# Attention output formed already transposed from a normalised P, on four array positions

## What was changed

P is normalised before it is transposed: the row sums and their reciprocals are formed after the exponential, and GpSimd multiplies P by them (`p_norm`). `attend` takes V as the stationary operand (64 keys by 64 channels) and the transposed P as the moving one (32 queries), so that O comes out with its channels on the partitions; heads c and c+4 lie one above the other there, on partitions 0 to 63 and 64 to 127, and Wo's rows are loaded in that order. `turn_o` and `o_norm` are gone, and ScalarE copies O from the scores' bank instead of the transposes' bank. The orders of the parts on all engines and of the banks' users are new; the residual and the layer norm of the feed-forward block come a step later. Left out of the diff: the order of the DMA queue, the first load of Wo, and one wait of the feed-forward block.

```diff
...
-        PJ = [("vev0", 1), ("vev1", 1), ("sin_q0", 0), ("sin_q1", 0), ("sin_k0", 0), ("sin_k1", 0)]
-        TB = [("evO0", 2), ("evP1", 2), ("ev_q0", 1), ("evO1", 2),
-              ("ev_q1", 1), ("ev_k0", 1), ("ev_k1", 1), ("evP0", 1)]
-        SB = [("sub1", 2), ("on1", 2), ("sub0", 1), ("on0", 1)]
-        F6 = [("gat1", 3), ("res", 2), ("add2", 3)]
-        F7 = [("gat0", 3), ("gat2", 3), ("cen", 2), ("fsd", 2), ("norm", 2)]
+        PJ = [("sin_k1", 1), ("vev0", 1), ("vev1", 1), ("sin_q0", 0), ("sin_q1", 0), ("sin_k0", 0)]
+        TB = [("evP0", 2), ("evP1", 2), ("ev_q0", 1), ("ev_q1", 1), ("ev_k0", 1), ("ev_k1", 1)]
+        SB = [("sub1", 2), ("evO0", 2), ("evO1", 2), ("sub0", 1)]
+        F6 = [("add2", 4), ("gat1", 3), ("res", 2)]
...
@@ -385,11 +387,19 @@
                         sp.wait_ge(S["sin_" + f], BATCH * (layer - 1))
                 sp.dma_start(tab_t[layer % 2][:, :], tables[:, 512 * layer:512 * layer + 512]).then_inc(S["tab_in"], 16)
 
+            def wo_rows(layer):
+
+                for v in range(2):
+                    for g in range(2):
+                        a = INNER + 512 * g
+                        sp.dma_start(wo_t[64 * g:64 * g + 64, 512 * v:512 * v + 512],
+                                     w_att[layer, 64 * v:64 * v + 64, a:a + 512]).then_inc(S["wo_in"], 16)
+
             def next_wo(layer):
 
                 sp.wait_ge(S["yp0"], BATCH * layer)
                 sp.wait_ge(S["yp1"], BATCH * layer)
-                sp.dma_start(wo_t[:, :], w_att[layer, :, INNER:2 * INNER]).then_inc(S["wo_in"], 16)
+                wo_rows(layer)
 
             def next_w1(layer):
 
...
@@ -653,7 +663,7 @@
 
             def turn_p(u, t):
 
-                pe.wait_ge(S["exp"], 2 * u.n + t + 1)
+                pe.wait_ge(S["pn"], 2 * u.n + t + 1)
                 vacated(pe, u, TB, f"evP{t}")
                 for c in range(PAIRS):
                     i = pe.transpose(t_ps[:, 128 * c:128 * c + 128], pr[t][:, 128 * c:128 * c + 128], ident)
@@ -664,31 +674,25 @@
                 pe.wait_ge(S[f"evP{t}"], u.n + 1)
                 if t == 0:
                     pe.wait_ge(S[f"v_in{u.slot}"], 256 * u.twos + 256)
-                vacated(pe, u, SB, f"on{t}")
-                for c in range(PAIRS):
+                vacated(pe, u, SB, f"evO{t}")
+                for c in range(PAIRS // 2):
                     for w in range(4):
                         for v in range(2):
-                            p = slice(64 * v, 64 * v + 64)
-                            a = 512 * v + 64 * c
-                            i = pe.matmul(s_ps[32 * w:32 * w + 32, a:a + 64], pt[t][p, c, 32 * w:32 * w + 32],
-                                          vw[u.slot][p, 4 * t + w, 64 * c:64 * c + 64], start=True, stop=True,
-                                          skip_group_check=True)
+                            for g in range(2):
+                                p = slice(64 * v, 64 * v + 64)
+                                a = 64 * (c + 4 * g)
+                                o = 512 * v + 128 * c + 32 * w
+                                i = pe.matmul(s_ps[64 * g:64 * g + 64, o:o + 32], vw[u.slot][p, 4 * t + w, a:a + 64],
+                                              pt[t][p, c + 4 * g, 32 * w:32 * w + 32], start=True, stop=True,
+                                              skip_group_check=True)
                 i.then_inc(S["pv"], 1)
-
-            def turn_o(u, t):
-
-                pe.wait_ge(S[f"on{t}"], u.n + 1)
-                vacated(pe, u, TB, f"evO{t}")
-                for c in range(PAIRS):
-                    i = pe.transpose(t_ps[:, 128 * c:128 * c + 128], pr[t][:, 128 * c:128 * c + 128], ident)
-                i.then_inc(S["trO"], 1)
 
             def out_proj(u, t, first):
 
                 pe.wait_ge(S[f"evO{t}"], u.n + 1)
                 if first:
                     if u.b == 0:
-                        pe.wait_ge(S["wo_in"], 16 * u.layer + 16)
+                        pe.wait_ge(S["wo_in"], 64 * u.layer + 64)
                     vacated(pe, u, F6, "res")
                 for c in range(PAIRS):
                     i = pe.matmul(P6[:, 128 * t:128 * t + 128], wo[:, c, :], ot[:, c, 128 * t:128 * t + 128],
@@ -750,32 +754,30 @@
                         part(u, *args)
 
                 run(scores, 2, 1)
-                run(hidden, 3, 0)
-                run(turn_o, 2, 0)
-                run(hidden, 3, 1)
+                run(project, 1, "k1")
+                run(mean, 3)
+                run(turn_p, 2, 0)
+                run(down, 4)
+                run(variance, 3)
                 run(project, 1, "v0")
-                run(hidden, 3, 2)
+                run(attend, 2, 0)
+                run(project, 1, "v1")
                 run(turn_p, 2, 1)
-                run(project, 1, "v1")
+                run(project, 0, "q0")
+                run(spread, 3)
                 run(turn, 1, "q0")
                 run(attend, 2, 1)
-                run(project, 0, "q0")
-                run(turn_o, 2, 1)
-                run(out_proj, 2, 0, True)
+                run(hidden, 3, 0)
                 run(turn, 1, "q1")
                 run(project, 0, "q1")
                 run(turn, 1, "k0")
-                run(out_proj, 2, 1, False)
+                run(hidden, 3, 2)
+                run(hidden, 3, 1)
+                run(turn, 1, "k1")
                 run(scores, 1, 0)
-                run(turn, 1, "k1")
-                run(mean, 2)
                 run(project, 0, "k0")
-                run(down, 3)
-                run(turn_p, 1, 0)
-                run(variance, 2)
-                run(attend, 1, 0)
-                run(project, 0, "k1")
-                run(spread, 2)
+                run(out_proj, 2, 1, True)
+                run(out_proj, 2, 0, False)
 
             pe.wait_ge(S["pads"], 68)
             for l in range(LAYERS):
@@ -1021,7 +1023,7 @@
 
                 dve.wait_ge(S["mx"], 2 * u.n + t + 1)
                 if u.earlier(1):
-                    dve.wait_ge(S["trO"], 2 * u.n + t - 1)
+                    dve.wait_ge(S["trP"], 2 * u.n + t - 1)
                 nc.vector.tensor_tensor(pr[t].rearrange("p (c v j) -> p v c j", c=PAIRS, v=2),
                                         s_ps.rearrange("p (v c j) -> p v c j", v=2, c=PAIRS),
                                         rep(mx[t].rearrange("p (v c) -> p v c", v=2), 3, 2 * WINDOW), ALU.subtract)\
@@ -1036,16 +1038,9 @@
             def row_inv(u, t):
 
                 dve.wait_ge(S["sum"], 2 * u.n + t + 1)
+                if u.earlier(1):
+                    dve.wait_ge(S["pn"], 2 * u.n + t - 1)
                 nc.vector.reciprocal(rsi[t], rs[t]).then_inc(S["rcp"], 1)
-
-            def o_norm(u, t):
-
-                dve.wait_ge(S["pv"], 2 * u.n + t + 1)
-                dve.wait_ge(S["rcp"], 2 * u.n + t + 1)
-                nc.vector.tensor_tensor(pr[t].rearrange("p (c v n) -> p v c n", c=PAIRS, v=2),
-                                        s_ps.rearrange("p (v c n) -> p v c n", v=2, c=PAIRS),
-                                        rep(rsi[t].rearrange("p (c v) -> p v c", v=2), 3, DH), ALU.mult)\
-                    .then_inc(S[f"on{t}"], 1)
 
             def residual(u):
 
@@ -1098,40 +1093,38 @@
                     if u is not None:
                         part(u, *args)
 
-                run(o_norm, 2, 0)
+                run(row_sum, 2, 0)
+                run(residual, 3)
+                run(row_inv, 2, 0)
+                run(row_max, 2, 1)
+                run(less_max, 2, 1)
+                run(cosine, 1, "k1")
+                run(centre, 3)
+                run(sine, 1, "k1")
+                run(row_sum, 2, 1)
+                run(norm_max, 1, "q")
+                run(norm2, 1, "k0")
+                run(row_inv, 2, 1)
+                run(norm_inv, 1, "q")
+                run(rstd, 3)
+                run(norm2, 1, "k1")
+                run(norm_max, 1, "k")
                 run(add_down, 4)
+                run(norm_inv, 1, "k")
                 run(normal, 3)
-                run(norm_max, 1, "q")
-                run(cosine, 1, "k1")
-                run(row_max, 2, 1)
-                run(sine, 1, "k1")
-                run(less_max, 2, 1)
-                run(gate, 3, 0)
-                run(norm_inv, 1, "q")
-                run(gate, 3, 1)
-                run(norm2, 1, "k1")
-                run(norm2, 1, "k0")
-                run(row_sum, 2, 1)
-                run(row_inv, 2, 1)
-                run(norm_max, 1, "k")
-                run(o_norm, 2, 1)
-                run(norm_inv, 1, "k")
                 run(cosine, 0, "q0")
                 run(sine, 0, "q0")
                 run(norm2, 0, "q0")
+                run(gate, 3, 0)
                 run(cosine, 0, "q1")
+                run(norm2, 0, "q1")
                 run(sine, 0, "q1")
-                run(residual, 2)
+                run(gate, 3, 1)
+                run(row_max, 1, 0)
+                run(less_max, 1, 0)
```

(109 more changed lines are left out.)

## The program it belongs to

```python
def local_attention(q, k, v):                       # (b, h, n, d) = (8, 16, 256, 64), w = 32
    ...                                             # bk2, bv2: keys and values of a window and the one before it
    sim = jnp.einsum('bhwie,bhwje->bhwij', bq, bk2) * QK_SCALE
    sim = jnp.where(mask, -jnp.finfo(sim.dtype).max, sim)
    attn = jax.nn.softmax(sim, -1)
    out = jnp.einsum('bhwij,bhwje->bhwie', attn, bv2)
    return out.reshape(b, h, n, d)

def attn_layer(x, Wqkv, qs, ksc, Wo):
    ...                                             # q, k: l2 norm, scale, rotary
    out = local_attention(q, k, v)
    out = out.transpose(0, 2, 1, 3).reshape(b, n, INNER)
    return out @ Wo

for i in range(DEPTH):                              # DEPTH = 6
    x = attn_layer(shift_tokens(x), Wqkv[i], q_scale[i], k_scale[i], Wo[i]) + x
    x = ffn_layer(shift_tokens(x), ln_g[i], ln_b[i], W1[i], b1[i], W2[i], b2[i]) + x
```

## The kernel as it stood

| | before |
|---|---|
| median of 3 runs | 2257.1 us (2252.11 to 2262.68) |
| the profiled execution's own time | 2254.83 us |
| span of its records | 2253.0 us |
| TensorE matmuls busy | 1988.1 us (88%) |
| TensorE weight loads busy | 1571.8 us (70%) |
| ScalarE busy | 1660.7 us (74%) |
| VectorE busy | 1617.1 us (72%) |
| GpSimd busy | 911.5 us (40%) |
| chain that ended last | PE 64%, ACT 19%, issue 11%, DVE 5%, DMA 1% |

### Its profile

One profiled execution on the slowest core, in us unless ns is written; L12 is line 12 of the kernel. 1 busy time (PEld: TensorE's weight loads), 2 busy tenths in 40 slices (PEclk: granted clock), 3 DMA queues, 4 the chain that ended last, 5 costly groups with the idle time before them and its releaser, 6 DMA issues.

```text
span 2253.0 us, 80220 instructions
## 1 busy us (share of the span) xinstructions
PE 1988.1 (88%) x34460; PEld 1571.8 (70%) x34460; DVE 1617.1 (72%) x2621; ACT 1660.7 (74%) x2430; POOL 911.5 (40%) x489
## 2 busy tenths in 40 slices
PE   6999997678989899898989999989899989899986
PEld 5465564457877777777777777777777777787775
DVE  2877784367777777787777778776778787777763
ACT  2488788357877777787777777777778777787774
POOL 1000000154546454454545464535554546454540
PEclk8999999789999999999999999999999999999998
DMA  3000000022313231333222232312232314232221
GB/s 141 1 1 1 0 0 1 5 63 51 72 37 100 52 82 38 72 76 71 65 59 55 65 80 67 77 38 69 70 87 47 72 38 100 53 76 47 64 63 29
DMA packets 68454, 123.18 MB, mean 55 GB/s; under 512 B 14800, under 2 KB 16720, under 8 KB 67600
## 3 DMA queue, kind: packets, MB, share of 16 engines
q1 hardware_dynamic: 68112, 118.19, 21.5%
HBM read 21.15 MB, written 2.62 MB: 11 GB/s over the span
## 4 chain that ended last, share of the span: by engine, by line
PE 64%; ACT 19%; issue 11%; DVE 5%; DMA 1%; SPq 0%; ACTq 0%; DVEq 0%
PE ps L632 8%; PE ps L694 8%; PE ps L673 6%; PE ps L649 6%; PE ps L620 6%; PE ps L621 4%; PE ps L624 4%; ACT arena L1322 4%; PE ps L683 4%; ACT L1322 3%; PE ps L500 2%; PE ps L731 2%; PE ps L659 2%; ACT arena L1329 2%; ACT arena L1316 2%
## 5 line engine op out<-in xcount | busy, mean ns | idle before, releaser
L1478 POOL TENSOR_TENSOR arena<-arena 128x1024 f32<-128x1024 f32 x192 | 455.2, 2372 | 435.0 <-DVE arena L987 435.0
L1485 POOL TENSOR_TENSOR arena<-arena 128x1024 f32<-128x1024 f32 x192 | 361.6, 1903 | 394.7 <-DVE arena L1012 394.7
L975 DVE TENSOR_TENSOR arena<-ps,tab 128x1024 f32<-128x1024 f32 x192 | 234.3, 1220 | 154.9 <-ACT arena L1290 144.9
L1316 ACT ACTIVATE arena<-ps 128x1024 f32<-128x1024 f32 x192 | 196.3, 1022 | 167.5 <-PE ps L632 167.5
L620 PE MATMUL ps<-w_hi,x_hi 128*128 128x512 f32 x576 | 271.0, 470 | 36.3 <-DVE arena L987 22.6
L1290 ACT ACTIVATE arena<-ps 128x1024 f32<-128x1024 f32 x192 | 195.7, 1019 | 133.0 <-PE ps L624 133.0
L621 PE MATMUL ps<-w_lo,x_hi 128*128 128x512 f32 x576 | 234.5, 407 | 1.4 <-issue 1.4
L987 DVE TENSOR_TENSOR arena<-ps,tab 128x1024 f32<-128x1024 f32 x192 | 233.2, 1214 | 0.0
L995 DVE TENSOR_REDUCE arena<-arena 128x16 f32<-128x1024 f32 x192 | 228.1, 1209 | 0.0
L1045 DVE TENSOR_TENSOR arena<-ps,arena 128x1024 f32<-128x1024 f32 x96 | 117.5, 1224 | 144.3 <-PE ps L673 144.3
L632 PE MATMUL ps<-consts,arena 128*128 128x128 f32 x1536 | 205.6, 277 | 5.1 <-issue 3.9
(11 more groups left out here) (133 smaller groups left out, 3997.6 us busy)
## 6 DMA issues: line engine op xcount, KB each, us to landing
arena<-arena SPq DMA_DIRECT2D x672, 128.0 KB
arena<-arena SPq DMA_DIRECT2D x96, 64.0 KB
arena<-w_qk SPq DMA_DIRECT2D x10, 512.0 KB, 3.7
arena<-w_att SPq DMA_DIRECT2D x6, 512.0 KB, 3.8
wo<-w_att SPq DMA_DIRECT2D x6, 512.0 KB, 4.6
w<-w_ffn SPq DMA_DIRECT2D x6, 341.0 KB, 3.0
tables<-arena SPq DMA_DIRECT2D x1, 1536.0 KB, 5.1
tab<-tables SPq DMA_DIRECT2D x6, 256.0 KB, 2.7
```

Of the source, the lines that this page charges most:

```text
L975: nc.vector.tensor_tensor(rotated[f].rearrange("p (h d) -> p h d", d=DH), p_ps.rearrange("p (h d) -> p h d", d=DH), rep(tab[u.layer % 2][: ...
L1316: nc.scalar.activation(dst, t_ps.rearrange("p (c t) -> p c t", c=PAIRS), ACT.Copy)\
L1478: nc.gpsimd.tensor_tensor(rotated[f], rotated[f], sines[int(f[1])], ALU.add).then_inc(S["add_" + f], 1)
L1485: nc.gpsimd.tensor_tensor(r, r, rep(ninv[f], 2, DH), ALU.mult).then_inc(S["scl_" + f], 1)
```

## Forecast, written ahead of the run

TensorE was taken to set the pace in the six-layer loop; 2.1 - 0.6 + 1.0 = 2.5 us a step, about 120 us over 48 steps, less some 5 us, gave 2142 us, 8 in 10 between 2075 and 2215.

## Timing with the edit

Run time went down by 3.7%.

The changed kernel takes 2172.8 us (median of four runs, 2168.6 to 2177.6) against 2254.7 us before (now also a median of four): a ratio of 0.963, with a 95% interval of 0.960 to 0.966, or 82 us less. The profiled execution took 2172.44 us, its span is 2170.4 us.

The account below looks back on a forecast made before the run.

Parts of the forecast that it names:

- The main cause: Six-layer loop: removing the transposes of O takes 102.4 us, 2.1 us a step, off TensorE, almost all on the path.
- The wider weight loads of `attend`: Attention-output matmuls: loading 64 columns, streaming 32, on four positions instead of eight, costs 0.3 us a tile, 0.6 a step.
- Idle time: TensorE in the loop: idle time falls by about 1 us a step, with the new order and fewer table loads.
- the deeper pipeline's end: At the pipeline's end: its greater depth takes some 5 us off the gain.
- The saved table loads: ScalarE in each step: three table loads instead of six, 3.8 us less of ScalarE.
- The rival on the other side: `attend` loads' time goes with columns, 2.7 us a step more; longer wait for normalised P; near 2290 us; slower 0.13.

## Review

### Why the prediction was right, and where its sum was off

The kernel was forecast at 2142 us (2075 to 2215), faster with a chance of 0.82. It came to 2172.8 us from 2254.7, 82 us less where some 115 were forecast.

**The main cause holds: TensorE sets the pace, and the transposes of O were 102.4 us of its work, which are gone.** In the changed kernel, issuing as many transposes again (of q, twice) made TensorE busy 81 us longer and the kernel 79 us slower, back to 0.998 of the time before. As far as these stand for the transposes of O, the rest of the change (the new order, fewer table loads, wider weight loads, a load of V weights that comes late) comes to nothing in sum. But work taken away is worth its full time only in the new order. The prediction put the transposes on the path because TensorE hardly waits before them. In the kernel before, with seven of eight of them cut and nothing else, that was true of some 60% only: the kernel gained 39 us for 65 us less of work, since the projections then waited 59 instead of 23 us for VectorE's sine to free their bank. With VectorE's multiply of O cut as well that wait stayed at 58 us, so the length of the multiply isn't its cause; that the order of VectorE's parts is, is what is left and wasn't run alone. In the new order the wait is 19 us.

**The wider weight loads of `attend`: the mechanism was right, the size was half of what was measured.** The prediction put 0.3 us a tile, 0.6 a step, on loading 64 columns instead of 32 and on four positions of the array instead of eight. (A tile's `attend` is 64 matmuls of the program and 128 records; the prediction's 256 a step is right, its "two of 128 in each of two tiles" counts double.) Measured are 2.13 us against 1.56 over all tiles, 0.57 a tile and 54.5 us in all, which leaves 49 us of TensorE's work saved and not the 72 that were forecast. With the loads cut back to 32 columns, on the same four positions, `attend` took 1.44 us a tile, 0.69 less: the width is the cost, and four positions with 32 columns streamed are no slower than eight with 64. The Trainium skill, "TensorE: Matmul & The Clock Gate", section "LDWEIGHTS (loading the stationary operand)", says the time of a load goes with its columns, not its rows. The traces agree with it in direction and not in size: a load took 107 ns with 32 columns and 136 ns with 64, both of 64 rows, and 143 ns with 128 columns and 128 rows; no run varies the rows alone.

**Idle time: near the forecast size (0.7 us a step against 1.0), which is luck.** The forecast fall was to come from waits for other engines. These rose, from 163 to 181 us. Without the late load of V weights (told below) they come to 145, so within the layers the waits did fall, by some 18 us, and the layer ends ate it. What fell besides, from 92 to 44 us, are gaps in which the profile shows TensorE waiting for nothing, most of them amid the short matmuls of the scores and of `attend`, and the prediction hadn't counted on those.

Inside `attend` these gaps go with its pace: 7.8 us of them with its loads at 64 columns, 31.8 with 32. So the kernel lost less by the wider loads than `attend` did: with narrow loads `attend` took 66 us less, TensorE as a whole 47, and the kernel only 27. What makes these gaps, and why the scores' own fell too (47 to 26 us) at the same pace, the runs don't show.

**What the prediction overlooked: the layer ends.** Before the change, the load of the next layer's V weights was issued ahead of the 16 copies of V; after it, behind them, 11.4 us later. ScalarE waits 36.8 us in five places for it, and TensorE waits for the copy behind that in ScalarE's queue. With the two swapped back and nothing else changed, the kernel took 0.946 of the time before instead of 0.963, 38 us less. That is about all that the forecast lacked: it had priced the steps within a layer, and no reordered wait of the DMA queue. Its 5 us for the deeper pipeline's end were not measured by themselves.

**The saved table loads: counted rightly, their worth open.** Six a step became three, and the prediction had them within its microsecond of idle time. In the old order three fewer gave 18 us, so they were mostly covered there; with most transposes cut as well, 53 us. In the new order three more a step, at two places of ScalarE's queue, cost 204 us, all of the 4.3 us that they and their tiny operations take. TensorE's idle time makes up 103 us of it; it is also busy 92 us longer with the same instructions, of which the lower granted clock (0.932 over a span of 2365 us, 0.955 over 2170 without) explains some 63, an estimate from the two clocks and spans; the rest is open. The Trainium skill, "ScalarE: Activation LUTs", section "What ACT_TABLE_LOAD costs", gives 1283 ns for the load. Every group of loads in these traces has that mean; what a load costs the kernel hangs on what stands behind it. How many of the 82 us the three saved loads carry, at the places where they stood, no run shows.

**The rival on the other side**, loads whose time doubles with their width (2.7 us a step), together with a longer wait for the normalised P, didn't come about: `attend` grew by 36%, 1.1 us a step, and the transposes of P wait 10.8 us where they had waited 46.7.

The new order as such wasn't run alone. The changed kernel with narrow loads stands at 0.951, the old order without most of the transposes and with as few table loads at 0.977: 57 us lie between them. Up to 27 are the transposes still left in the latter. The others come from the order, the bank of the transposes used six times a step instead of eight, the division by the row sums moved to GpSimd, and `attend`'s own 12 us less, against the late load of V weights that only the former has; these weren't parted.

### What to carry to other kernels

Work taken from the busiest engine is worth its full time only where the order lets the engine use it: look for the wait that ends next (here the projections' bank, freed by VectorE's sine) before counting the whole of it. When a product is turned round, price the weight loads from a row with as many columns; here 64 columns instead of 32 cost 0.69 us a tile on the same positions, and fewer positions with less streaming cost nothing. In a diff that moves waits, read the queue of DMA issues too: one load behind 16 copies cost 38 us, almost half of what the whole change gained.

### What the runs showed of the hardware that was not expected

- Pairs of a load and a matmul on parts of the array follow each other by the load's width: 12.2 ns a pair with 32-column loads on eight positions and 64 columns streamed (149.9 us / 12288), 11.3 ns with 32-column loads on four positions and 32 streamed (138.3 us / 12288), 16.6 ns with 64-column loads on the same four (204.4 us / 12288). Halving the positions and the streaming together changed it by 8%; the two weren't parted.
- In `attend`, faster pairs came with more gaps for which the profile shows no cause: 22 gaps of 31.8 us in all at 11.3 ns a pair, 21 of 28.1 us at 12.2 ns (the kernel before), 11 of 7.8 us at 16.6 ns. Pace isn't all of it: the scores kept theirs (12.5 and 12.2 ns a pair), and their gaps fell from 47 to 26 us.
- An engine that is busy 68% of the time can have no room at all in certain places: 208 us more of ScalarE's work made the kernel 204 us slower.
- A wait of TensorE can cost more than its length: after one of 7.4 us, eight transposes took 1.94 us at a granted clock of 0.50, where eight had taken 1.04 just before it.
